# A vision-transformer layer with 64 routed experts: rows are scattered to their experts ahead of the expert loop, and results back to their tokens within it

## The edit

- Routing runs in three batches of 5, 7 and 7 tiles, each with its own normalisation, top-2 choices and ranks. An expert now owns a fixed stretch of 2432 rows in `x_dram`, so a token's slot needs only its expert and its rank, not the totals.
- For each tile and each of its four picks, GpSimd scatters 128 rows to `x_dram`, 76 scatters in all. A row has 130 words: the normalised token, its number (token and pick), and its weight. The rows of a batch lie in one of two rings, `rows4`; one of them lies in `w`, where the last eight experts' weights belong, and these are loaded after the second batch was sent.
- SyncE and ScalarE write 64 rows of filling behind each expert's last row, 64 transfers, with numbers that lie out of bounds.
- In the expert loop SyncE loads each half tile by a plain transfer at a register's address, and GpSimd scatters y, already weighted by ScalarE's copy, to its token and pick in `y_dram`. The rings are eight deep. A slot's rows are loaded again once the scatter that took its numbers has landed.
- Registers are loaded eight at a time, and the loop is written out, not a loop of the sequencers.
- Behind the loop SyncE loads the four results of a tile in one plain transfer; GpSimd and VectorE add them.
- In the attention, `xs` and the copy into it are gone; v is made by four matmuls straight from `xnT`, ahead of the bias.
- `c_all` is computed by GpSimd between the last scatter of rows and the first scatter of y.

```diff
-RING = 6
+RING = 8
+BATCHES = (0, 5, 12, TILES)
+LARGEST = 7
+LATE = 8
+CAP = TILES * P
+FILL = EXPERTS * CAP
+PICKED = T * PICKS
+NOWHERE = 1 << 30
+ROW = D + 2
+GOT = 4
+AT_ONCE = 8
...
-        xn_dram = nc.dram_tensor("xn_dram", [TP, D], F32, kind="Internal").ap()
-        y_dram = nc.dram_tensor("y_dram", [SLOTS, D], F32, kind="Internal").ap()
+        x_dram = nc.dram_tensor("x_dram", [FILL + HALF, ROW], F32, kind="Internal").ap()
+        y_dram = nc.dram_tensor("y_dram", [PICKED, D], F32, kind="Internal").ap()
...
+        rows4 = [at([P, LARGEST, PICKS, ROW]),
+                 w[:, (EXPERTS - LATE) * W_COLS:(EXPERTS - LATE) * W_COLS + LARGEST * PICKS * ROW].rearrange(
+                     "p (i k c) -> p i k c", k=PICKS, c=ROW)]
...
-        xg = at([P, RING, D])
+        xg = at([P, RING, ROW])
         xgT = at([P, 2, P])
         w_now = at([P, 3, 2, W_COLS])
         hidT = at([P, 2, 2, P])
         y_sb = at([P, RING, D])
+        c_part = at([P, TILES, 2, NE])
+        c_prod = at([P, TILES, NG, NE])
...
-        y_got = at([P, 2, PICKS, D])
+        y_got = at([P, GOT, PICKS, D])
+        y_pair = at([P, 2, 2, D])
+        y_sum = at([P, 2, D])
...
+        def numbers(eng, table, first, n, largest):
+            _, v = nc.values_load_multi_w_load_instructions(
+                table[0:1, first:first + n], engines=(eng.engine,), min_val=0, max_val=largest,
+                skip_runtime_bounds_check_because="VectorE bounds what it writes to the table")
+            return v
+        def fill_rows(eng, e0, e1):
+            for e in range(e0, e1):
+                if (e - e0) % AT_ONCE == 0:
+                    first = numbers(eng, fill_base, e, AT_ONCE, FILL - HALF)
+                eng.dma_start(x_dram[ds(first[(e - e0) % AT_ONCE], HALF)], fill[:, :]).then_inc(S["filled"], 16)
+        def scatters_to(r):
             return -(-(EXPERT_TILES - r) // RING)
+        batches = list(zip(BATCHES, BATCHES[1:]))
+        def sent(b):
...
+            return sum(batches[k][1] - batches[k][0] for k in range(b % 2, b + 1, 2)) * PICKS
...
+            sp.dma_start(x_dram[FILL:FILL + HALF], fill[:, :]).then_inc(S["spare_filled"], 16)
...
+            late = PAIRS - LATE * PAIRS // EXPERTS
...
-                sp.dma_start(w[:, p * piece:(p + 1) * piece], w_dram[:, p * piece:(p + 1) * piece]).then_inc(S["w_loaded"], 16)
-            per_store = -(-TILES // XN_STORES)
-            for k in range(XN_STORES):
-                a, b = k * per_store, min(TILES, (k + 1) * per_store)
-                sp.wait_ge(S["xn_kept"], b)
-                sp.dma_start(xn_dram[a * P:b * P].rearrange("(i p) d -> p i d", p=P), xn_row[:, a:b]
-                             ).then_inc(S["xn_stored"], 16)
-            with sp.Fori(0, EXPERT_TILES // RING, 1) as turn:
-                j = turn * RING
-                for r in range(RING):
-                    sp.wait_ge(S["y_done"], j + r + 1 + 2)
-                    sp.dma_start(y_dram[ds((j + r) * P, P)], y_sb[:, r]).then_inc(y_stored[r], 16)
-            for j in range(EXPERT_TILES // RING * RING, EXPERT_TILES):
-                sp.wait_ge(S["y_done"], j + 1 + 2)
-                sp.dma_start(y_dram[j * P:(j + 1) * P], y_sb[:, j % RING]).then_inc(y_stored[j % RING], 16)
+                if p < late:
+                    load_w(p)
+            sp.wait_ge(dispatched[1], 16 * sent(1))
+            for p in range(late, PAIRS):
+                load_w(p)
+            sp.wait_ge(S["counts_known"], 1)
+            fill_rows(sp, 0, EXPERTS // 2)
+            sp.wait_ge(S["tiles_known"], 1)
+            sp.wait_ge(S["spare_filled"], 16)
+            sp.wait_ge(S["filled"], 16 * EXPERTS)
+            for b in (len(batches) - 2, len(batches) - 1):
+                sp.wait_ge(dispatched[b % 2], 16 * sent(b))
+            for j in range(EXPERT_TILES):
+                slot = j % RING
+                if j >= RING:
+                    sp.wait_ge(y_scattered[slot], j // RING * 16)
+                if j % (AT_ONCE // 2) == 0:
+                    n = min(AT_ONCE, (EXPERT_TILES - j) * 2)
+                    first = numbers(sp, tile_base, j * 2, n, FILL)
+                for x in range(2):
+                    row = first[j % (AT_ONCE // 2) * 2 + x]
+                    sp.dma_start(xg[x * HALF:(x + 1) * HALF, slot], x_dram[ds(row, HALF)]).then_inc(x_got[slot], 16)
+            for r in range(RING):
+                sp.wait_ge(y_scattered[r], 16 * scatters_to(r))
             rows = out.rearrange("b s d -> (b s) d")
-            with sp.Fori(0, (TILES - 1) // 2, 1) as turn:
-                i = turn * 2
-                for r in range(2):
-                    sp.wait_ge(S["acc_done"], i + r + 1)
-                    sp.dma_start(rows[ds((i + r) * P, P)], acc[:, r]).then_inc(out_stored[r], 16)
-            sp.wait_ge(S["acc_done"], TILES)
-            sp.dma_start(rows[(TILES - 1) * P:T], acc[0:LAST, 0]).then_inc(out_stored[0], 16)
+            picks = y_dram.rearrange("(t k) d -> t k d", k=PICKS)
+            def load_y(i):
+                n = P if i < TILES - 1 else LAST
+                sp.dma_start(y_got[0:n, i % GOT], picks[i * P:i * P + n]).then_inc(y_loaded[i % GOT], 16)
+            for i in range(GOT):
+                load_y(i)
+            for i in range(TILES):
+                n = P if i < TILES - 1 else LAST
+                sp.wait_ge(S["acc_done"], i + 1)
+                sp.dma_start(rows[i * P:i * P + n], acc[0:n, i % 2]).then_inc(out_stored[i % 2], 16)
+                if i + GOT < TILES:
+                    sp.wait_ge(S["pair_added"], i + 1)
+                    load_y(i + GOT)
...
+            def dispatch(b):
+                i0, i1 = batches[b]
+                if b >= 2:
+                    pool.wait_ge(dispatched[b % 2], 16 * sent(b - 2))
+                g.iota(rows4[b % 2][:, 0:i1 - i0, :, D].bitcast(I32), pattern=[[P * PICKS, i1 - i0], [1, PICKS]],
+                       base=i0 * P * PICKS, channel_multiplier=PICKS).then_inc(S["ids_placed"], 1)
+                pool.wait_ge(S["ids_placed"], b + 1)
+                pool.wait_ge(S["slots_ready"], b + 1)
+                for i in range(i0, i1):
+                    n = P if i < TILES - 1 else LAST
+                    for k in range(PICKS):
+                        g.indirect_dma_start(x_dram, bass.IndirectOffsetOnAxis(pos_i[0:n, i, k:k + 1], 0),
+                                             rows4[b % 2][0:n, i - i0, k], None).then_inc(dispatched[b % 2], 16)
+            for b in range(len(batches)):
+                dispatch(b)
+            for b in (len(batches) - 2, len(batches) - 1):
+                pool.wait_ge(dispatched[b % 2], 16 * sent(b))
+            pool.wait_ge(S["tiles_known"], 1)
...
-            pool.wait_ge(S["xn_stored"], 16 * XN_STORES)
-            pool.wait_ge(S["table_done"], 1)
+            for a, out_ in ((0, call), (1, c_prod)):
+                ins = g.tensor_tensor(out_, oh1[a].unsqueeze(3).to_broadcast([P, TILES, NG, NE]),
+                                      c_part[:, :, a].unsqueeze(2).to_broadcast([P, TILES, NG, NE]), ALU.mult)
+            link(ins)
+            g.tensor_tensor(call, call, c_prod, ALU.add).then_inc(S["c_ready"], 1)
             for j in range(EXPERT_TILES):
                 slot = j % RING
-                if j >= RING:
-                    pool.wait_ge(S["x_turned"], j - RING + 1)
-                g.indirect_dma_start(xg[:, slot], None, xn_dram, bass.IndirectOffsetOnAxis(slot_token[:, j:j + 1], 0)
-                                     ).then_inc(gathered[slot], 16)
-            for r in range(RING):
-                pool.wait_ge(y_stored[r], 16 * stores_of(r))
+                pool.wait_ge(S["y_done"], j + 1)
+                g.indirect_dma_start(y_dram, bass.IndirectOffsetOnAxis(xg[:, slot, D:D + 1].bitcast(I32), 0),
+                                     y_sb[:, slot], None, bounds_check=PICKED - 1, oob_is_err=False
+                                     ).then_inc(y_scattered[slot], 16)
             for i in range(TILES):
-                r = i % FETCHED
-                if i >= FETCHED:
-                    pool.wait_ge(S["acc_done"], i - FETCHED + 1)
-                for k in range(PICKS):
-                    g.indirect_dma_start(y_got[:, r, k], None, y_dram,
-                                         bass.IndirectOffsetOnAxis(pos_i[:, i, k:k + 1], 0)).then_inc(y_fetched[r], 16)
+                pool.wait_ge(y_loaded[i % GOT], 16 * (i // GOT + 1))
+                if i >= 2:
+                    pool.wait_ge(S["acc_done"], i - 1)
+                n = P if i < TILES - 1 else LAST
+                g.tensor_tensor(y_pair[0:n, i % 2], y_got[0:n, i % GOT, 0:2], y_got[0:n, i % GOT, 2:4], ALU.add
+                                ).then_inc(S["pair_added"], 1)
+                pool.wait_ge(S["pair_added"], i + 1)
+                g.tensor_tensor(y_sum[0:n, i % 2], y_pair[0:n, i % 2, 0], y_pair[0:n, i % 2, 1], ALU.add
+                                ).then_inc(S["sum_added"], 1)
...
```

(240 more changed lines are left out.)

449 lines of the change are left out of this document (149 added, 300 removed).

## What the kernel has to compute

```python
h = tok_embed(x)                                   # 64 images x 36 patches, 128 wide
h = concat([cls_tok, h], axis=1)                   # 64 x 37 = 2368 tokens
h = h + attention(layernorm(h))                    # 8 heads, 37 x 37 in each image
xt = layernorm(h).reshape(-1, 128)
logits1 = xt @ g1                                  # 8 groups
v1, i1 = top_k(logits1, 2);  w1 = softmax(v1)
logits2 = einsum('td,gde->tge', xt, g2)            # 8 experts in each group
v2, i2 = top_k(logits2, 2);  w2 = softmax(v2)
c1, c2 = one_hot sums of w1, w2                    # 4 experts of 64 for each token
hid = relu(einsum('td,gedh->tgeh', xt, W1) + b1)   # 256 wide
y = einsum('tgeh,gehd->tged', hid, W2) + b2
out = h + einsum('tg,tge,tged->td', c1, c2, y)     # written dense here; only 4 of 64 terms differ from 0
```

## The kernel as it stood

| | |
|---|---|
| time, median of three | 500.82 us |
| the profiled execution's own time | 501.14 us |
| its span in the profile | 499.4 us |
| busy: TensorE, VectorE, ScalarE, GpSimd | 341.5, 319.4, 207.8, 291.2 us |
| chain of waits: GpSimd, TensorE, issue, VectorE | 37, 30, 13, 11% |
| of it gathers (L560) and fetches (L571) | 21 and 14% |
| y store (64 KB), from issue to landing | 1.6 us |

### Its profile

One profiled execution on the slowest core, in us unless ns is written; L12 is line 12 of the kernel. 1 busy time (PEld: TensorE's weight loads), 2 busy tenths in 40 slices (PEclk: granted clock), 3 DMA queues, 4 the chain that ended last, 5 costly groups with the idle time before them and its releaser, 6 DMA issues.

```text
span 499.4 us, 13152 instructions
## 1 busy us (share of the span) xinstructions
PE 341.5 (68%) x4073; PEld 236.9 (47%) x4073; DVE 319.4 (64%) x905; ACT 207.8 (42%) x771; POOL 291.2 (58%) x346
## 2 busy tenths in 40 slices
PE   3999789999967800525799999999999631222210
PEld 2666357777744500113577777777776421111100
DVE  0244457677747689996599999999998323323232
ACT  1334356666646610035366666666665411010100
POOL 5075785556502250701777777777775177777773
PEclk9999999999985555555699999999999855555555
DMA  8800019667620100000333333433369322222221
GB/s 320 293 16 5 3 45 367 225 200 233 215 87 26 54 22 0 0 0 0 68 94 95 95 95 92 94 91 92 93 86 71 62 63 63 62 66 63 67 67 40
DMA packets 34374, 46.52 MB, mean 93 GB/s; under 512 B 7440, under 2 KB 26064, under 8 KB 34352
## 3 DMA queue, kind: packets, MB, share of 16 engines
q1 hardware_dynamic: 28528, 34.30, 21.2%
q0 software_dynamic: 5824, 11.94, 12.6%
HBM read 36.70 MB, written 9.52 MB: 93 GB/s over the span
## 4 chain that ended last, share of the span: by engine, by line
POOL 37%; PE 30%; issue 13%; DVE 11%; ACT 4%; DMA 3%; POOLq 0%; DVEq 0%; ACTq 0%
POOL arena L560 21%; POOL arena L571 14%; PE bank L729 5%; PE bank L773 3%; PE bank L788 3%; PE bank L793 3%; DMA arena<-xn_dram,arena 3%; PE bank L807 2%; PE bank L825 2%; PE bank L781 1%; PE bank L777 1%; PE bank L801 1%; PE bank L886 1%; DVE arena L1111 1%; DVE arena L1061 1%
## 5 line engine op out<-in xcount | busy, mean ns | idle before, releaser
L560 POOL DMA_INDIRECT arena<-xn_dram,arena x106 | 115.3, 1088 | 54.2 <-issue 31.4
L684 ACT ACTIVATE arena<-bank,arena 128x64 f32<-128x64 f32 x318 | 76.7, 312 | 65.6 <-PE bank L886 65.6
L1159 DVE COPY arena<-w 128x514 f32 x212 | 97.1, 498 | 0.3 <-issue 0.3
L571 POOL DMA_INDIRECT arena<-y_dram,arena x76 | 72.3, 952 | 37.2 <-issue 22.9
L886 PE MATMUL bank<-arena 128*64 128x64 f32 x1696 | 74.0, 231 | 2.2 <-DVE arena L1159 0.2
L886 PEld LDWEIGHTS bank<-arena 128*64 128x64 f32 x1696 | 59.2, 140 | 22.0 <-DVE arena L1159 20.6
L1182 DVE SCALAR_TENSOR_TENSOR arena<-arena 128x128 f32<-128x128 f32 x76 | 27.0, 356 | 63.2 <-DMA arena<-y_dram,arena 56.6
L896 PE MATMUL bank<-arena 128*64 128x128 f32 x848 | 65.7, 275 | 0.4 <-ACT arena L684 0.4
L913 PE MATMUL bank<-b,arena 64*128 64x128 f32 x38 | 14.6, 485 | 62.8 <-DVE arena L1177 61.7
L896 PEld LDWEIGHTS bank<-arena 128*64 128x64 f32 x848 | 45.6, 139 | 0.6 <-ACT arena L684 0.6
L1153 DVE COPY arena<-bank 128x128 f32<-128x128 f32 x106 | 31.0, 292 | 17.4 <-PE bank L879 10.5
(11 more groups left out here) (170 smaller groups left out, 621.5 us busy)
## 6 DMA issues: line engine op xcount, KB each, us to landing
w<-w_in SPq DMA_DIRECT2D x32, 514.0 KB, 4.2
w<-patches_in SPq DMA_DIRECT2D x8, 864.0 KB, 5.7
y_dram<-arena SPq DMA_DIRECT2D x106, 64.0 KB, 1.6
arena<-xn_dram,arena POOLq DMA_INDIRECT x106, 2.8
arena<-y_dram,arena POOLq DMA_INDIRECT x76, 2.5
out<-arena SPq DMA_DIRECT2D x18, 64.0 KB, 1.7
xn_dram<-hT SPq DMA_DIRECT2D x3, 320.0 KB, 2.5
wp<-small_in SPq DMA_DIRECT2D x1, 385.0 KB, 3.0
```

The lines of the kernel that those rows point to most:

```text
L560: g.indirect_dma_start(xg[:, slot], None, xn_dram, bass.IndirectOffsetOnAxis(slot_token[:, j:j + 1], 0)).then_inc(gathered[slot], 16)
L571: g.indirect_dma_start(y_got[:, r, k], None, y_dram, bass.IndirectOffsetOnAxis(pos_i[:, i, k:k + 1], 0)).then_inc(y_fetched[r], 16)
L684: last = s.activation(hidT[:, before, half, x * HALF:(x + 1) * HALF], bank[2 + before][:, col:col + HALF], ACT.Relu, bias=w_now[:, (slot - ...
L1159: last = v.tensor_copy(w_now[:, slot % 3, x], w[:, ds(e[x] * W_COLS, W_COLS)])
```

## Timing with the edit

Run time went up by 2.5%.

The changed kernel takes 513.22 us (median of four, 512.01 to 514.62) against 500.76 us measured beside it: a ratio of 1.0248, 95% interval 1.022 to 1.0276. It is slower. The profiled execution took 513.08 us, its span is 511.1 us.

What follows compares the result with a forecast made beforehand. GpSimd's indirect transfers were taken as the bound. Scatters of y starting near 297 us, about 61 lost, land by 448; the shorter tail ends the span near 483 to 487, 13 to 16 us earlier: 488 us predicted, 468 to 511.

Steps and rivals of the forecast that it cites:

- The dispatch: Before the expert loop: 76 scatters of rows beside three-batch routing, from 176 to about 286 us; scatters of y start near 297.
- The tail behind the loop: Behind the expert loop: 100 us of fetching become dense loads; 1.56 us a tile, 30 us for 19, plus 5.
- the loop's period: Expert loop: 106 scatters of y replace the gathers on GpSimd at 1.39 us a tile, landing by 448 us.
- The way to slower that I named: Expert loop: rows reload only after their slot's scatter lands; near 12 us against 8 x 1.39 = 11.1; 5 us landings give 512.
- My own terms with 5 us: Expert loop, one slot's round: transpose to copied y 4.8 us, scatter 1.4, landings, hand-overs; scatters landing in 5 us, 1.65 a tile.

## Looking back

### Why the prediction was wrong

I forecast 488 us (468 to 511), faster; it became 513.2, slower and outside the range.

**What held.** The dispatch, by which rows are scattered to their experts before the loop: I put the first scatter of rows at 176 us, the end of all at 286 and the first scatter of y at 297; the trace has 179.0, 282.8 and 294.7. A scatter to DRAM costs GpSimd about what a gather or fetch cost (965 to 1,000 ns against 952 to 1,088). The tail behind the loop: I took 30 us for 19 tiles at 1.56 and 5 for load and store; it took 39.4 instead of 103.1 us, at 1.55 to 1.56 a tile. Up to SyncE's last store it is 33.0 us. The rest is GpSimd's drain at the end of the program, which I had not counted: it ends 6.2 us after SyncE is done, where it was 1.1 us in the kernel before.

**The step that failed** is the loop's period: "At 1.39 us they land by 448". I carried the old 1.39 us a tile over because GpSimd still made one indirect transfer a tile. The loop ran at 1.665 us a tile, and the last y landed at 471.65, 24 us later; that alone is more than the 12.5 us by which the kernel is slower. GpSimd's scatters were not the limit: they waited 44.5 us for y. Two things that the change itself brings set the pace:

- SyncE's issue of loads. Each half tile is a transfer of its own, and one load from a register's address takes SyncE 0.65 us (0.47 in the transfer's instruction, the rest around it), two a tile 1.3 us, with registers 1.47; with a ring of 16 slots, where no load waited for a scatter, it was 1.57, already more than 1.39. This term was missing from my sum: I took the loads for free because they left GpSimd. With one load a tile instead of two (half of the rows left out, in the scatters too) and eight slots as before, the loop from first to last scatter fell from 174.8 to 156.7 us, and the kernel took 495.1 us.
- The round trip of a slot. A slot is loaded again only after its scatter has landed, and for that SyncE waited 13.1 us in the loop. With 16 slots instead of 8 and both loads the loop fell to 162.9 us, the kernel to 503.6.

With both, 16 slots and half of the loads, it was 1.35 us a tile and the kernel took 482.7 us, below my 488. That fits the rest of the sum. The main cause that the kernel is slower is the loop at 1.665 us a tile, where I had 1.39: SyncE's two loads and the round trip over eight slots together. Of the 33.5 us by which the loop from first to last scatter fell with both away, the second load made 18 to 22 and the short ring 12 to 15. Whether the second load costs this by its issue alone, or in part by its traffic, stays open. Before, neither limit was there: GpSimd gathered up to six slots ahead, with 0.30 us of issue between two gathers.

**The way to slower that I named** was that a slot's round would be longer than eight periods: near 12 us against 11.1, and with landings of 5 us a loop at 1.65 us and 512 us. 513.2 came, by luck. My own terms with 5 us make 14 us, over eight slots 1.75 us a tile, and some 526 us, not 512. The scatters landed in 3.0 to 4.1 us on the chain within the loop, not in 5. And SyncE's time is missing from that round: a slot's own round took 13.0 us where I read it, of which 1.5 are registers and the issue of its two loads, and the fourth of four tiles that SyncE loads behind one wait has its last load issued 5.4 us after the wait. So the mechanism was half of it. It should also have had more weight. My own 12 us against 11.1 already said that the ring binds, at 1.5 us a tile instead of 1.39; carried into the sum, that alone gives some 500 us, no gain at all.

The Trainium skill, in "DMA: Bandwidth & Descriptors", section "Anatomy of one DMA — SWDGE (gpsimd) path", says that a transfer's fixed cost is mostly the wait for completion, and that this delay can be long when the target is HBM. The trace gives the whole landing of a scatter into `y_dram`, 3.0 to 4.1 us on the chain, and not how much of it is that wait.

**Small terms.** The attention ends 2.1 us later, which I had put at no change; four matmuls for v took the place of two and a copy, and TensorE is busy 81.4 us instead of 79.2 between 64 and 148. No run tested whether that is the reason.

### What to carry to other kernels

When a transfer moves from one queue to another, price it on the new queue, per issue, and not only its bytes: here 212 loads at 0.65 us each, with the reads of registers, are 156 us of SyncE's time (106 tiles at 1.47) in the 178.6 in which it issued them. For a ring whose slot waits until a store has landed, add up one slot's round, from its store to the store of the slot's next tile, the queueing behind other slots' loads included, and divide by the depth (here 13.0 us over 8, 1.63 us); if that comes near the period of the loop, the ring already binds. A chain of waits can run over other slots, and then it spans another number of tiles (here 16.9 us over ten). And when the old limiter's work leaves the loop's bound, forecast from the next one, not from the old period.

### What the runs showed of the hardware

- An issue of a load at a register's address takes SyncE 0.47 us, 0.65 from one to the next; single ones took up to 1.66 us. In the changed kernel all 15 issues of 0.72 us or more overlap a 16 KB packet of the instruction queue; that this is the reason is not shown.
- A scatter landed 2.1 us after its start when it was the last (469.53), and after 3.0 to 4.1 us on the chain within the loop.
- GpSimd's drain at the end of the program took 9.24 to 9.25 us from the start of its last sum in the changed kernel and in all four runs made from it, and 13.5 us in the kernel before. With the sums ended some 7 us earlier it no longer set the end of the span.
- While GpSimd computed `c_all` (282.9 to 293.9), VectorE's two copies of weights for the second tile took 4.19 us together, 1.77 and 2.50 each; the mean of all 212 copies is 0.48. The timeline of the changed kernel:

```profile
287.10 4.19 DVE L1148 COPY arena<-w 128x514 f32 x2
```
